# Graph network on one core: projections moved into the dense passes, and all columns of the max passes gathered

### What does this kernel compute?

```python
h = relu(layernorm(x))                       # before each layer
# layer 0 (two convolutions), layer 1 (one)
mean = segment_sum(h[src], dst) / max(cnt, 1)
y = mean @ W_l + b + h @ W_r                 # relu after the first of layer 0
# layer 2 (two convolutions)
msg = x[src] @ W_msg + edge_attr @ W_edge
agg = segment_max(msg, dst)                  # 0 for a node with no edge
y = leaky_relu(agg + x @ W_root + b)
# layer 3 (two convolutions)
y = segment_sum((x @ W)[src], dst) + b
y = relu(graph_norm(y)) + identity
```

### Which lines change?

Stages `edges` (sum) and `project` are one stage `fused` where the dense form runs. Inside a dense pass VectorE writes the reduced tile straight into the staging buffer of the transposes. TensorE transposes tile b-1 and projects tile b-2 behind the sum of tile b; ScalarE copies between them. When a group of 7 tiles is projected, VectorE takes it, applies the norm and the split, and does so between the reductions of the next group; the last group comes behind the pass. The parts of the first pass's result go into a second buffer. In layer 3 the scaling of the sums is left out of the dense form. In the max passes all 16 columns of each half are gathered, and the one-hot picking, its loads and its tables are gone. One branch around the whole stage list replaces the branches around each pass, on every engine.

```diff
+FUSED = [
+    ("setup",),
+    ("norm", "norm parts"),
+    ("fused", "mean", [("agg", "L0_gnn_W1_l"), ("h", "L0_gnn_W1_r")], "relu", "h2", "parts"),
+    ("fused", "mean", [("agg", "L0_gnn_W2_l"), ("h2", "L0_gnn_W2_r")], "add", "x", "norm parts"),
+    ("fused", "mean", [("h", "L1_gnn_W_self"), ("agg", "L1_gnn_W_neigh")], "add", "x", "norm"),
+    ("project", [("h", "L2_gnn_W1_msg")], "copy", "agg", "", None),
+    ("edges", "agg", "max", "some", ("h", "L2_gnn_W1_root", "h2")),
+    ("project", [("h2", "L2_gnn_W2_msg")], "copy", "agg", "", (0, "h2", "leaky")),
+    ("edges", "agg", "max", "some", ("h2", "L2_gnn_W2_root", "h")),
+    ("combine", (1, "h", "leaky_add"), "norm parts"),
+    ("fused", None, [("agg", "L3_gnn_W1")], "copy", "agg2", ""),
+    ("graphnorm", 0, "h", "h2"),
+    ("fused", None, [("agg", "L3_gnn_W2")], "copy", "agg2", ""),
+    ("graphnorm", 1, "h2", "x"),
+]
+PARTS_OF_PASS = [0, 1, 0, 0, 0]
...
 # GpSimd, in a max pass
-                        for s in slots[hf]:
+                        for s in range(HALF):
                             gather(msg[:, hf, s, :], table, idx_stage[:, hf, s:s + 1], q["gathered"][n][hf])
...
 # ScalarE
+                def stage_tile(q, g, b):
+                    j = 1 - names.index("agg")
+                    wait_from_one(act, tile_turned, q * GROUP, g * GROUP + b + TILES * n - 6)
+                    act.copy(node_stage[:, j, b, :], node_tile[names[j]][:, bass.ds(tile_at(q, g, b), 1), :]
+                             .rearrange("p t f -> p (t f)")).then_inc(tile_staged, 1)
+                def copy_turned(q, g, b):
+                    act.wait_ge(tile_turned, tile_at(q, g, b) + TILES * n + 1)
+                    wait_from_one(act, tile_projected, q * GROUP, g * GROUP + b + TILES * n - 6)
+                    act.copy(nodeT[0:D, 0:len(names), b, :], ps_turned[:, 0:len(names), :]
+                             ).then_inc(tile_lhs_ready, 1)
...
 # TensorE
+                def sum_tile(q, g, b):
+                    buf = b % A_BUFS
+                    uses = len(range(buf, GROUP, A_BUFS))
+                    pe.wait_ge(a_loaded[buf], q * (16 * uses) + 16 * (uses * (g + GROUPS * n) + b // A_BUFS + 1))
+                    wait_from_one(pe, tile_reduced, q * GROUP, g * GROUP + b + TILES * n - 2)
+                    for t in range(TILES):
+                        last = pe.matmul(ps[:, b % 4, 0:PARTS * D], a_buf[:, buf, :, t],
+                                         part_bufs[PARTS_OF_PASS[n]][:, t, :, :].rearrange("p k f -> p (k f)"),
+                                         start=(t == 0), stop=(t == TILES - 1))
+                    last.then_inc(a_used[buf], 1)
+                def turn_tile(q, g, b):
+                    pe.wait_ge(tile_reduced, tile_at(q, g, b) + TILES * n + 1)
+                    if len(names) == 2:
+                        pe.wait_ge(tile_staged, tile_at(q, g, b) + TILES * n + 1)
+                    wait_from_one(pe, tile_lhs_ready, q * GROUP, g * GROUP + b + TILES * n)
+                    for j in range(len(names)):
+                        last = pe.transpose(ps_turned[:, j, :], node_stage[:, j, b, :], ident[:, :])
+                    last.then_inc(tile_turned, 1)
+                def project_tile(q, g, b):
+                    pe.wait_ge(tile_lhs_ready, tile_at(q, g, b) + TILES * n + 1)
+                    wait_from_one(pe, group_taken, q, g + GROUPS * n)
+                    for j, (_, w) in enumerate(operands):
+                        last = pe.matmul(ps_product[:, b, :], nodeT[:, j, b, :], w_all[:, WEIGHTS.index(w), :],
+                                         start=(j == 0), stop=(j == len(names) - 1))
+                    last.then_inc(tile_projected, 1)
+                def group(q, g):
+                    for b in range(GROUP):
+                        sum_tile(q, g, b)
+                        if b >= 1:
+                            turn_tile(q, g, b - 1)
+                        elif g:
+                            turn_tile(q, g - 1, GROUP - 1)
+                        if b >= 2:
+                            project_tile(q, g, b - 2)
+                        elif g:
+                            project_tile(q, g - 1, GROUP - 2 + b)
...
 # TensorE, in a max pass
-                                for p in range(len(PICKED[hf])):
-                                    pe.wait_ge(hot_ready[p], ...)
-                                    for t in range(TILES):
-                                        last = pe.matmul(ps_pick[p], hot[:, p, t, :], ...)
...
 # VectorE
+                def reduce_tile(q, g, b):
+                    buf = b % A_BUFS
+                    uses = len(range(buf, GROUP, A_BUFS))
+                    dve.wait_ge(a_used[buf], q * uses + uses * (g + GROUPS * n) + b // A_BUFS + 2)
+                    wait_from_one(dve, tile_turned, q * GROUP, g * GROUP + b + TILES * n - 6)
+                    sums = ps[:, b % 4, 0:PARTS * D].rearrange("p (k f) -> p f k", k=PARTS)
+                    if scale is None:
+                        dve.tensor_reduce(node_stage[:, j, b, :], sums, AX.X, ALU.add).then_inc(tile_reduced, 1)
+                    else:
+                        tile_chain(dve.tensor_reduce(part_sum[:, b, :], sums, AX.X, ALU.add))
+                        dve.tensor_scalar(node_stage[:, j, b, :], part_sum[:, b, :],
+                                          scale[:, bass.ds(tile_at(q, g, b), 1)], None, ALU.mult
+                                          ).then_inc(tile_reduced, 1)
+                def take_products(q):
+                    at = (slice(None), bass.ds(q * GROUP, GROUP), slice(None))
+                    dve.wait_ge(tile_projected, q * GROUP + TILES * n + GROUP)
...
+                    last.then_inc(group_taken, 1)
+                    if then:
+                        dve.wait_ge(group_taken, q + GROUPS * n + 1)
+                        go_on(then, to, q, roots, parts, lambda at: group_tmp[:, :, :])
+                def group(q, g):
+                    for b in range(GROUP):
+                        reduce_tile(q, g, b)
+                        if g and b == 1:
+                            take_products(q)
...
 # VectorE, in a max pass
-                if how == "max":
-                    dve.wait_ge(q["table_stored"], 16 * (n + 1))
-                    for v, to in ((agg[:, 0:SPLIT, :], pick_parts[0]), (agg[:, SPLIT:TILES, :], pick_parts[1])):
...
-                    for p in reversed(range(HALF_PICKS)):
-                        make_hot(p, 0)
...
-                            for p in range(len(PICKED[hf])):
-                                dve.wait_ge(pick_ready[p], ...)
-                                if p == 0:
-                                    make_hot(p, 1 - hf)
-                                dve.tensor_reduce(msg[:, hf, PICKED[hf][p], :], ...).then_inc(pick_read[p], 1)
...
 # every engine
-            for i, k, stage in numbered():
-                ...
-                        with pe.If(dense):
-                            dense_pass(m)
-                        with pe.Else():
-                            mend(sets[how], m)
+            with pe.If(dense):
+                run_stages(FUSED)
+            with pe.Else():
+                run_stages(STAGES)
```

More of the change, by code:

```diff
@@ L202, in build @@
                        .rearrange("p (a n t) -> p a n t", t=TILES, n=P))
[L204 to L208, removed]
+        part_sum = sb("part_sum", [P, GROUP, D])
         eaT = sb("eaT", [P, 2, HALF // QUAD, P])
@@ L413, in build, with tile_at, wait_from_one @@
         LAST_N = N - LAST * P
+        def tile_at(q, g, b):
+            return q * GROUP + (g * GROUP + b)
+        def wait_from_one(engine, what, q, n):
+            if not isinstance(q, int) or q + n > 0:
+                engine.wait_ge(what, q + n)
         block = ctx.enter_context(nc.Block())
@@ L497, in _, with fused_pass @@
             store_blocks(6, WIN_GROUPS)
+            def fused_pass(n):
+                with sp.Fori(0, GROUPS) as r:
+                    for b in range(GROUP):
+                        uses = len(range(b % A_BUFS, GROUP, A_BUFS))
+                        sp.wait_ge(a_used[b % A_BUFS], r * uses + uses * GROUPS * n + b // A_BUFS + 1)
+                        sp.dma_start(a_buf[:, b % A_BUFS, :, :].rearrange("p n t -> p (n t)").bitcast(bf16),
+                                     adjacency[bass.ds(r * GROUP + b, 1), :, :].rearrange("a p n -> (a p) n")
+                                     ).then_inc(a_loaded[b % A_BUFS], 16)
@@ new lines, in sum_pass, with max_pass @@
+            def sum_pass(q, n, source):
+                sp.dma_start(by_tile(table), node_tile[source][:, :, :]).then_inc(q["table_stored"], 16)
+                with sp.Fori(0, STEPS) as r:
+                    for hf in range(2):
+                        store_running(r, hf, q, n)
+            def max_pass(q, n, source):
+                sp.dma_start(by_tile(table), node_tile[source][:, :, :]).then_inc(q["table_stored"], 16)
```

(168 more changed lines are left out.)

516 lines of the change are left out of this document (210 added, 306 removed).

### Where does the old version spend its time?

How to read it: one execution, slowest core, us unless ns; L and a number is a source line. 1 busy time by engine, 2 the same in 40 slices (tenths; PEclk the granted TensorE clock), 3 DMA queues, 4 the chain that set the end, 5 groups by cost and what they waited for, 6 DMA issues and landing times.

```text
span 7378.5 us, 94064 instructions
## 1 busy us (share of the span) xinstructions
PE 4972.3 (67%) x33737; PEld 4036.4 (55%) x33737; DVE 3673.9 (50%) x5899; ACT 885.9 (12%) x1264; POOL 3729.3 (51%) x3139
## 2 busy tenths in 40 slices
PE   1444598979766666666666556666666666639596
PEld 1444598979744444444444344444444444439595
DVE  4777412131255565556565555656565656551413
ACT  1999001010100000000000000000000000000000
POOL 4033000000067777777777777777777777730000
PEclk9855798979678888888888768888888888869697
DMA  1123231313122322233233223322232323223132
GB/s 55 68 73 83 83 136 68 139 48 139 35 70 82 87 85 84 83 86 85 83 85 84 75 65 85 86 82 85 84 87 82 86 82 87 79 77 129 57 128 68
DMA packets 266782, 621.07 MB, mean 84 GB/s; under 512 B 102015, under 2 KB 129887, under 8 KB 266734
## 3 DMA queue, kind: packets, MB, share of 16 engines
q1 hardware_dynamic: 166094, 468.53, 19.2%
q0 software_dynamic: 100640, 151.96, 8.6%
HBM read 415.28 MB, written 205.04 MB: 84 GB/s over the span
## 4 chain that ended last, share of the span: by engine, by line
POOL 41%; PE 19%; issue 14%; DVE 7%; DMA 2%; ACT 1%; POOLq 0%; DVEq 0%; ACTq 0%
POOL edge_and_blocks L558 40%; PE ps L771 16%; PE ps L803 2%; DVE edge_and_blocks L1125 2%; DMA edge_and_blocks<-table,idx_stage 2%; DVE edge_and_blocks L1120 1%; POOL agg_sb L558 1%; PE ps L797 1%; ACT nodeT L680 0%; DVE g_sum L1257 0%; DMA table<-agg_sb 0%; DVE h_sb L1165 0%; DVE tmp_sb L1164 0%; DVE group_var L1167 0%; DVE group_mean L1162 0%
## 5 line engine op out<-in xcount | busy, mean ns | idle before, releaser
L558 POOL DMA_INDIRECT edge_and_blocks<-table,idx_stage x2842 | 3408.3, 1199 | 2288.4 <-DMA table<-agg_sb 1422.9
L771 PE MATMUL ps<-edge_and_blocks 128*128 128x288 bf16 x12005 | 1484.4, 288 | 241.8 <-DVE col L1212 111.8
L831 PE MATMUL ps<-tmp_sb,edge_and_blocks 128*128 128x288 bf16 x9408 | 1530.7, 334 | 125.0 <-DVE edge_and_blocks L1109 82.8
L771 PEld LDWEIGHTS ps<-edge_and_blocks 128*128 128x128 fp8e4 x12005 | 1475.0, 146 | 250.9 <-issue 242.7
L831 PEld LDWEIGHTS ps<-tmp_sb,edge_and_blocks 128*128 128x128 bf16 x9408 | 1061.1, 114 | 572.9 <-issue 161.4
L1125 DVE SCALAR_TENSOR_TENSOR edge_and_blocks<-edge_and_blocks,keep_stage 128x96 f32<-128x96 f32 x3136 | 1007.9, 321 | 110.6
L1073 DVE TENSOR_TENSOR edge_and_blocks<-pick_row,node_code 128x6272 bf16<-128x6272 int16 x298 | 1011.8, 3423 | 87.0 <-DVE edge_and_blocks L1125 57.9
L819 PE MATMUL ps<-ident,edge_and_blocks 128*128 128x128 f32 x784 | 193.6, 393 | 1155.9 <-DMA edge_and_blocks<-edge_tail 1155.9
L1115 DVE COPY idx_stage<-src_sb 128x16 int32 x196 | 36.3, 185 | 1545.8 <-DMA edge_and_blocks<-table,idx_stage 1545.3
L819 PEld LDWEIGHTS ps<-ident,edge_and_blocks 128*128 128x128 f32 x784 | 124.0, 195 | 1215.9 <-issue 787.7
L1048 DVE TENSOR_REDUCE part_sum<-ps 128x96 f32<-128x288 f32 x245 | 112.0, 457 | 1270.2 <-PE ps L771 1270.2
(11 more groups left out here) (206 smaller groups left out, 2302.8 us busy)
## 6 DMA issues: line engine op xcount, KB each, us to landing
edge_and_blocks<-adjacency SPq DMA_DIRECT2D x245, 784.0 KB, 4.3
running<-edge_and_blocks SPq DMA_DIRECT2D x200, 768.0 KB, 4.0
edge_and_blocks<-table,idx_stage POOLq DMA_INDIRECT x2842, 2.4
edge_and_blocks<-in_edge_attr SPq DMA_DIRECT2D x196, 224.0 KB
adjacency<-edge_and_blocks SPq DMA_DIRECT2D x49, 784.0 KB
pick_row<-picked SPq DMA_DIRECT2D x198, 64.0 KB, 3.3
edge_and_blocks<-in_edge_attr SPq DMA_DIRECT2D x196, 30.0 KB
table<-agg_sb SPq DMA_DIRECT2D x2, 2352.0 KB, 10.0
```

The costliest lines, as they stand in the source:

```text
L558: pool.indirect_dma_start(to, None, frm, bass.IndirectOffsetOnAxis(ap=idx, axis=0)).then_inc(done, 16)
L771: last = pe.matmul(ps[:, b, 0:PARTS * D], a_buf[:, buf, :, t], parts[:, t, :, :].rearrange("p k f -> p (k f)"), start=(t == 0), stop=(t == ...
L831: last = pe.matmul(ps_pick[p], hot[:, p, t, :], rows.rearrange("p k f -> p (k f)"), start=(t == 0), stop=(t == TILES - 1))
```

### What were the times without the change?

| | |
|---|---|
| median of three runs | 7389.22 us (7383.36 to 7393.8) |
| profiled execution, its own time | 7380.33 us |
| its span | 7378.5 us |
| mean granted TensorE clock | 0.818 |
| PE busy | 4972.3 us (67%) |
| DVE busy | 3673.9 us (50%) |
| ACT busy | 885.9 us (12%) |
| POOL busy | 3729.3 us (51%) |
| chain that ended last | POOL 41%, PE 19%, issue 14%, DVE 7%, DMA 2% |

### Faster or slower?

The kernel now needs 7.3% less time.

The changed kernel takes 6845.95 us (median of 4 runs, 6840.74 to 6849.12) against 7386.29 us for the kernel before: a ratio of 0.927, with a 95% interval of 0.9254 to 0.9286. The profiled execution after took 6843.55 us, its span is 6841.7 us; 536.8 us less than the span before.

The account below looks back on a forecast made before the run. The prediction took GpSimd's gathers to pace the max passes, and low-clock TensorE work to fill gaps between dense passes. From 7389 us it took 358 (max passes) and 170 (dense passes): 6861 us, range 6805 to 6935.

Parts of the forecast that it names:

- a gather which meets a one-hot build on VectorE takes 3.70 us: Max passes: builds lengthen gathers from 0.94 us, costing GpSimd about 725 us over 2842 gathers; removing the builds ends this.
- The rival: Max passes: long gathers not due to builds, 294 more add 441 us, total 7660 us; chance of slower 0.03.
- 3 more gathers in each of 98 steps cost 294 x 1.25 = 367 us: Max passes: gathering all 32 columns of a step adds 294 gathers on GpSimd, 367 us.
- the net gain of the max passes: Max passes: 725 us saved by removing builds, less 367 us for added gathers, gives 358 us.
- The fused passes: Dense passes with transposes and projections among the sums: together 165 to 195 us gained, 170 taken for small stalls.
- the second gap: Between two dense passes, 1506.4 to 1615.5 us: 50 us of work replaces a gap of 109 us.
- The products inside a pass: Dense pass: 294 short transpose and projection products placed among the sums cost 35 us.
- The clock stayed at 0.99 inside the pass: Dense passes: TensorE's clock should stay high for the short products, against 0.52 in the gap between passes.
- Behind the second pass: After the dense pass: the last group's remaining work takes about 15 us.
- the other two gaps with two operands give 45 to 55 us: Other two gaps behind two-operand dense passes: slightly less gain than the first one estimated, 45 to 55 us each.
- The one-operand gaps: Two gaps behind one-operand dense passes, with 33.65 us of TensorE work at clock 0.50: about 20 us gained each.
- VectorE's norm and split of a group fits into the sums TensorE may run ahead: Dense passes: VectorE's norm and split, some 11 us per group, fits in the two sums TensorE may run ahead.

### Why was the prediction right, and where its terms were off?

The kernel went from 7386.29 to 6845.95 us; 6861 was forecast, in a range of 6805 to 6935. The mechanisms were right, but that the total came within 15 us is partly luck: the max passes gained 49 us less than forecast and the dense passes 61 us more.

**The main cause: the one-hot builds held up the gathers.** A max pass is paced by GpSimd, which gathers one column of edges after another, 0.94 us each with 0.30 us between them. The forecast read in the old trace that a gather which meets a one-hot build on VectorE takes 3.70 us, put this at 725 us in all, and said that it would vanish with the builds. It did: none of the 3136 gathers takes over 1.04 us now. With only the max passes changed the kernel took 7071.41 us, 309 us less than before. With the same builds put back in the changed kernel and nothing reading them it took 7555.2 us, 709 more, and the excess of the long gathers was 706 us. With a one-input reduction of the same length in the same places it took 6847.27 us, and with the TensorE products alone put back 6862.89 us, of which 14 of the 17 us more lie ahead of the first max pass. The rival, by which long gathers have another source and 7660 us would come out, is out. The 725 us were not the builds' alone: in the old trace the 298 gathers that began during a build exceed 0.944 us by 706 us, and 19 us lie on ten gathers beside the casts and subtractions that split the node rows, which went with the change as well.

The build compares two tensors that both lie in SBUF. VectorE's add of the edge term has one input in PSUM and takes 1.75 us, and no gather beside it is long; the reduction has one input. The Trainium skill (SBUF — State Buffer, "Who interferes with whom") says that a VectorE instruction with two SBUF inputs contends with a GpSimd instruction that reads SBUF, that whichever comes first has the shared ports for its whole length, and that one with at most one SBUF input outside certain modes does not contend. If a gather, which takes its row numbers from SBUF, counts as such an instruction, the build must stop it, and the reduction and the edge add must not: all three agree with the runs here (3.58 us, 0.94 us and 0.94 us for the gather beside them). A gather that came first did not visibly stop a build: of the 294 builds put back, 278 began while a gather ran and took 3.42 to 3.43 us, like the 16 others.

The 2-byte types of the build are not what matters: in the kernel before, a gather that began beside an f32 subtraction of two SBUF tensors (1.86 us, ending at 2084.15 us) took 2.23 us, to 2084.97. Nor is a second input the only way to hold up a gather: a cast of one SBUF tensor (3072 columns in 1.76 us) made the first gather of a pass take 1.77 us, while a cast at half that rate (1632 columns in 1.85 us) left its gather at 0.94. No run was made with an instruction that differs from the build in its second input alone.

**Three columns more cost more than forecast.** The step "3 more gathers in each of 98 steps cost 294 x 1.25 = 367 us" was under-sized. The gathers cost that, but with 16 in both halves of a step GpSimd also stops for about 2 us once in 112 gathers: 26 gaps, 46 us over the usual 0.30 us. With 15 and 16 gathers in the halves, or 14 and 15, there is none, and the kernel takes 6670.96 and 6428.26 us. So the net gain of the max passes was 309 us and not 358. The old trace could not show it, since it had 14 and 15. What makes the gaps stays open.

**Fused passes: right mechanism, under-sized.** Before, TensorE did the transposes and projections between two passes at the lower clock level, with waits for ScalarE and VectorE; now they lie among the sums of the pass, and VectorE's norm and split between its reductions. The fused passes were forecast at 170 us (165 to 195) and gave 231 by the traces, 225 by the difference of two kernels (6845.95 against 7071.41 with separate projections). About half of the shortfall is an addition that does not come out: the forecast's own terms, 59 us for the second gap, 45 to 55 for each of two others and 20 for each of two with one operand, make 189 to 209 us and not 165 to 195. The rest is in the terms:

- The products inside a pass were put at 35 us. Pass 2 went from 297.1 to 326.5 us, 29 us more. The clock stayed at 0.99 inside the pass, where the same products had run at 0.52 between passes (65 us busy in a gap of 109): this was forecast and is so. How much of the gain is the clock's and how much the overlap's, no run separates.
- Behind the second pass come 13 us (forecast 15), behind the first 7.5 and behind the third 9. So the second gap shrank by 66.8 us, forecast 59.
- The step "the other two gaps with two operands give 45 to 55 us" failed: it was not worked out from rows. The first gave 43.1, since that gap had been only 80.6 us. The third gave 74.6, since its gap of 104 us shrank as much as the second's, and the projection behind it, which the change doesn't touch, fell from 43.2 to 35.0 us. That stage ran at the 1.2 GHz level throughout before (0.50). Now TensorE comes to it from a pass at full clock and 9 us of little work, starts at the lower level (0.50), and is back at the higher one (0.99) after 20 us. A group of it then takes 3.64 us and not 5.86.
- The one-operand gaps were put at 20 us each, from a window at 0.50 behind pass 4, and gave 28.9 and 17.5. A pass grew by 13 and 14 us, and 3.3 us remain behind each. The gaps had been 45.4 and 34.9 us long: behind pass 5 the old projections ran in part at the higher level (0.80), so there was less to gain.
- "VectorE's norm and split of a group fits into the sums TensorE may run ahead": 10.4 us in one block (about 11 forecast), and the sums still start every 6.64 us. No stall was seen.

### What carries over to other kernels?

Before giving work to an idle engine, look at what the instruction does to its neighbour: with the builds VectorE was only 59% busy in a max pass, and they saved 3 gathers a step (3.7 us), but they cost GpSimd 7.2 us a step. Read it off the spread of one instruction's durations (0.94, then 3.70) and what ran beside the long ones, not off busy shares. And short TensorE work that sits between long passes at a low clock can be cheap inside them: here 65 us busy and 109 us of wall time became 29 us in the pass and 13 behind it. Before a term is copied from one gap to the next, read each gap's own length and clock: the five here were 80.6, 109, 104, 45.4 and 34.9 us.

### What did the runs show of the hardware that was not expected?

- Thirteen times in each max pass of 1568 gathers GpSimd stopped for 1.95 to 2.15 us (once 2.74) with no semaphore to wait for, exactly 112 gathers (7 halves of 16) apart, whatever VectorE or TensorE did. The spacing in time stretched with the gathers: 141.8 us, and 165 to 169 us with the builds. With 31 or 29 gathers a step it never came. Cause open.
- A gather that began during a build ended 0.81 to 0.83 us after the build, in all 298 cases before the change and all 292 with the builds put back, at a granted clock of 0.84 as at 0.58.
- Sixteen short VectorE instructions with two SBUF inputs (0.32 us each, the scan) right after another hold up a gather by 0.1 us at most (1.04 against 0.94 us), where one of 3.4 us holds it up until its end.
- In a window of 1000 us of a max pass TensorE was busy 312 us at a granted clock of 0.60 after the change, 680 us at 0.84 before it, and 716 us at 0.84 with the products put back. The first max pass took 1996.7 us in the changed kernel and 1995.9 us with the products.
